# Feed-forward weight quantization with seven stage buffers, earlier signs, later squares, and a sum of squares on GpSimd

### What is the reference?

```python
def rmsnorm(x):
    return x * jax.lax.rsqrt(jnp.mean(x * x, axis=-1, keepdims=True) + EPS)
def activation_quant(x):
    scale = 127.0 / jnp.clip(jnp.max(jnp.abs(x), axis=-1, keepdims=True), 1e-05, None)
    return jnp.clip(jnp.round(x * scale), -128, 127) / scale
def weight_quant(w):
    scale = 1.0 / jnp.clip(jnp.mean(jnp.abs(w)), 1e-05, None)
    return jnp.clip(jnp.round(w * scale), -1, 1) / scale
def bitlinear(x, w):
    return jnp.einsum('bsd,hd->bsh', activation_quant(rmsnorm(x)), weight_quant(w))
gate = jax.nn.silu(bitlinear(x, w_gate))
up = bitlinear(x, w_up)
ffn = bitlinear(gate * up, w_down)
x = _layernorm(x + ffn)
```

### Which lines change?

Pieces get seven stage buffers: the three old ones and four in memory that is free at that time (the ends of `h2` during the first 52 hidden tiles, the `wdq` buffers for the next ten, and, in the down part, the right halves of tiles of `h2` that are rounded already). Signs go into a ring of four fp8 tiles, where there were two bf16 ones, and ScalarE takes them three hidden tiles ahead (VectorE stays two tiles ahead). ScalarE squares the `h` of a tile after the Silu of the next tile, and VectorE takes the largest one tile later. In all blocks the sum of squares goes from VectorE to GpSimd. The stores of the final output stand in GpSimd's program among the sums of the next block. What is loaded and stored is the same, 512 KB a piece.

```diff
@@ -830,7 +830,7 @@
     gtr = [sb(fst, f"gtr{i}", [128, QB], F32) for i in range(2)]
     sqc = [sb(fst, f"sqc{i}", [128, QB], F32) for i in range(2)]
     stg = [sb(fst, f"stg{i}", [128, 1024], F32) for i in range(3)]
-    sgn = [sb(fst, f"sgn{i}", [128, 1024], BF16) for i in range(2)]
+    sgn = [sb(fst, f"sgn{i}", [128, 1024], FP8) for i in range(4)]
     wgu = [sb(fst, f"wgu{i}", [128, 2 * D], FP8) for i in range(3)]
     wdq = [sb(fst, f"wdq{i}", [128, 4096], FP8) for i in range(2)]
     gsc = sb(fst, "gsc", [128, NT], F32)
@@ -851,12 +851,12 @@
         return h2v[:, f:f + 5:4, 256:512]
 
...
-    d_stg, d_ws = [sem(f"d_stg{i}") for i in range(3)], [sem(f"d_ws{i}") for i in range(3)]
+    d_stg, d_ws = [sem(f"d_stg{i}") for i in range(7)], [sem(f"d_ws{i}") for i in range(3)]
...
-    sq_d, ac_d, st_mm, cb_ev = sem("sq_d"), sem("ac_d"), sem("st_mm"), sem("cb_ev")
+    sq_d, ac_d, ax_d, st_mm, cb_ev = sem("sq_d"), sem("ac_d"), sem("ax_d"), sem("st_mm"), sem("cb_ev")
     qm_d = sem("qm_d")
     tk_v, tk_q, ln_v, ln_q = sem("tk_v"), sem("tk_q"), sem("ln_v2"), sem("ln_q2")
     q_d, dn_b, dn_g, z_d, o_d = sem("q_d"), sem("dn_b"), sem("dn_g"), sem("z_d"), sem("o_d")
@@ -869,6 +869,28 @@
             return w.ap()[k // 4, :, (k % 2) * 1024:(k % 2 + 1) * 1024]
         return wd_h.ap()[(k - 256) // 4, :, (k % 4) * 1024:(k % 4 + 1) * 1024]
 
+
+
+
+    K1, K2, K3 = 4 * 52, 4 * 62, 264
+
+    def stage_no(k):
+        return k % 7 if k < K1 else (k - K1) % 5 if k < K2 else (k - K2) % 3 if k < K3 else (k - K3) % 7
+
+    STAGE_NO = [stage_no(k) for k in range(384)]
+    STAGE_PREV = [max([j for j in range(k) if STAGE_NO[j] == STAGE_NO[k]], default=-1) for k in range(384)]
+    STAGE_USE = [STAGE_NO[:k + 1].count(STAGE_NO[k]) for k in range(384)]
+
+    def stage(k):
+        r = STAGE_NO[k]
+        if r < 3:
+            return stg[r][:].rearrange("p (i c) -> p i c", i=4)
+        if k < K1:
+            return h2[:, (50 + 2 * r) * 512:(52 + 2 * r) * 512].rearrange("p (i c) -> p i c", i=4)
+        if k < K2:
+            return wdq[r - 3][:].bitcast(F32).rearrange("p (i c) -> p i c", i=4)
+        return h2v[:, 4 * (r - 3):4 * (r - 3) + 4, 256:512]
+
     def piece_scale(k):
         return 2 if k >= 256 else (0 if k % 4 < 2 else 1)
 
@@ -881,9 +903,12 @@
     def f_sync(sync):
         load_input(sync, 0)
         for k in range(384):
-            if k >= 3:
-                sync.wait_ge(tn_d, k - 2)
-            sync.dma_start(out=stg[k % 3][:], in_=piece_src(k)).then_inc(d_stg[k % 3], 16)
+            if STAGE_PREV[k] >= 0:
+                sync.wait_ge(tn_d, STAGE_PREV[k] + 1)
+            if k >= K3 and STAGE_NO[k] >= 3:
+                sync.wait_ge(q_d, 16)
+            sync.dma_start(out=stage(k), in_=piece_src(k).rearrange("p (i c) -> p i c", i=4)
+                           ).then_inc(d_stg[STAGE_NO[k]], 16)
         for b in range(1, NQB):
             sync.wait_ge(u_mm, NFH * b)
             load_input(sync, b)
@@ -930,6 +955,7 @@
                 t.then_inc(u_mm, 1)
 
             tensor.wait_ge(ac_d, NFH * (b + 1))
+            tensor.wait_ge(ax_d, NFH * (b + 1))
             if b == 0:
                 tensor.wait_ge(gb_ev, 1)
             else:
@@ -974,35 +1000,42 @@
 
     def f_scalar(scalar):
         def sign_piece(k):
-            scalar.wait_ge(d_stg[k % 3], 16 * (k // 3 + 1))
+            scalar.wait_ge(d_stg[STAGE_NO[k]], 16 * STAGE_USE[k])
             if k == 0:
                 scalar.wait_ge(f0_v, 2)
-            if k >= 2:
-                scalar.wait_ge(tn_d, k - 1)
+            if k >= 4:
+                scalar.wait_ge(tn_d, k - 3)
             s = piece_scale(k)
-            scalar.activation(sgn[k % 2][:], stg[k % 3][:], AF.Sign, bias=wsc[:, 3 + s:4 + s]).then_inc(sg_d, 1)
-
-        for k in range(8):
+            scalar.activation(sgn[k % 4][:].rearrange("p (i c) -> p i c", i=4), stage(k), AF.Sign, bias=wsc[:, 3 + s:4 + s],
+                              saturate=False).then_inc(sg_d, 1)
+
+        def square(i):
+            scalar.wait_ge(h2_d, i + 1)
+            if i >= 2:
+                scalar.wait_ge(ac_d, i - 1)
+                scalar.wait_ge(ax_d, i - 1)
+            scalar.activation(sqc[i % 2][:], h2v[:, i % NFH, :], AF.Square).then_inc(sq_d, 1)
+
+        for k in range(12):
             sign_piece(k)
         for b in range(NQB):
             for ht in range(NFH):
                 i = b * NFH + ht
-                if b == 0:
-                    nk = 4 * (ht + 2)
-                    for k in range(nk, min(nk + 2, 264)):
-                        sign_piece(k)
+                nk = 4 * (ht + 3)
                 scalar.wait_ge(g_ev, i + 1)
                 scalar.activation(gtr[i % 2][:], gtr[i % 2][:], AF.Silu).then_inc(si_d, 1)
                 if b == 0:
+                    for k in range(nk, min(nk + 2, 264)):
+                        sign_piece(k)
+                if ht > 0:
+                    square(i - 1)
+                if b == 0:
                     for k in range(nk + 2, min(nk + 4, 264)):
                         sign_piece(k)
-                scalar.wait_ge(h2_d, i + 1)
-                if i >= 2:
-                    scalar.wait_ge(ac_d, i - 1)
-                scalar.activation(sqc[i % 2][:], h2v[:, ht, :], AF.Square).then_inc(sq_d, 1)
-                if b > 0 and ht == 1:
+                if b > 0 and ht == 2:
                     scalar.wait_ge(ln_v, b)
                     scalar.sqrt(lnv[:, 16:20], lnv[:, 12:16]).then_inc(ln_q, 1)
+            square(b * NFH + NFH - 1)
             scalar.wait_ge(tk_v, b + 1)
             scalar.sqrt(ftm[:, 24:32], ftm[:, 0:8]).then_inc(tk_q, 1)
             if b == 0:
@@ -1012,10 +1045,39 @@
         scalar.sqrt(lnv[:, 16:20], lnv[:, 12:16]).then_inc(ln_q, 1)
 
     def f_gpsimd(gpsimd):
-        for ht in range(NFH):
+        def accumulate(b, ht):
+
+            i = b * NFH + ht
+            gpsimd.wait_ge(sq_d, i + 1)
+            if i > 0:
+                gpsimd.wait_ge(ac_d, i)
+            if ht == 0:
+                if b > 0:
+                    gpsimd.wait_ge(st_mm, b)
+                gpsimd.tensor_copy(ssum[:], sqc[i % 2][:]).then_inc(ac_d, 1)
+            else:
+                gpsimd.tensor_tensor(ssum[:], ssum[:], sqc[i % 2][:], OP.add).then_inc(ac_d, 1)
+
+        def store_gate_up(ht):
             gpsimd.wait_ge(tn_d, 4 * (ht + 1))
             gpsimd.dma_start(out=wgu_h.ap()[ht], in_=wgu[ht % 3][:]).then_inc(d_ws[ht % 3], 16)
+
+        def store_out(gm):
+            b, m = divmod(gm, 4)
+            gpsimd.wait_ge(o_d, gm + 1)
+            for n in range(4):
+                gpsimd.dma_start(out=out_h.ap()[gm * 128:(gm + 1) * 128, n * 512:(n + 1) * 512].rearrange(
+                    "p (e c) -> p e c", e=2), in_=zf(n, m)).then_inc(d_out, 16)
+
+        store_gate_up(0)
         for b in range(NQB):
+            for ht in range(NFH):
+                if b == 0 and ht + 1 < NFH:
+                    store_gate_up(ht + 1)
+                accumulate(b, ht)
+                if b > 0 and ht in (2, 3):
+                    for m in (2 * ht - 4, 2 * ht - 3):
+                        store_out(4 * b - 4 + m)
             for n in range(4):
                 if b == 0:
                     for J in range(n * 8, n * 8 + 8):
@@ -1029,13 +1091,8 @@
                     gpsimd.dma_start(out=h2v[:, f:f + 4, 256:512],
                                      in_=x2sp_h.ap()[b * 512:(b + 1) * 512, c:c + 256].rearrange(
                                          "(m p) c -> p m c", p=128)).then_inc(d_x2[n % 2], 16)
-            for m in range(4):
-                gm = b * 4 + m
-                gpsimd.wait_ge(o_d, gm + 1)
-                for n in range(4):
-                    gpsimd.dma_start(out=out_h.ap()[gm * 128:(gm + 1) * 128,
-                                                    n * 512:(n + 1) * 512].rearrange("p (e c) -> p e c", e=2),
-                                     in_=zf(n, m)).then_inc(d_out, 16)
+        for m in range(4):
+            store_out(4 * (NQB - 1) + m)
         gpsimd.wait_ge(d_out, 16 * 64)
 
     def f_vector(vector):
@@ -1055,19 +1112,18 @@
                     vector.wait_ge(d_wds[J % 2], 16 * (J // 2))
             vector.wait_ge(sg_d, k + 1)
             s = piece_scale(k)
-            vector.scalar_tensor_tensor(dst, stg[k % 3][:], wsc[:, 3 + s:4 + s], sgn[k % 2][:],
-                                        OP.is_gt, OP.min, saturate=False).then_inc(tn_d, 1)
-
-        def accumulate(b, ht):
+            vector.scalar_tensor_tensor(dst.rearrange("p (i c) -> p i c", i=4), stage(k), wsc[:, 3 + s:4 + s],
+                                        sgn[k % 4][:].rearrange("p (i c) -> p i c", i=4), OP.is_gt, OP.min, saturate=False).then_inc(tn_d, 1)
+
+        def largest(b, ht):
+
             i = b * NFH + ht
             vector.wait_ge(sq_d, i + 1)
             if ht == 0:
-                vector.tensor_copy(ssum[:], sqc[i % 2][:])
```

(14 more changed lines are left out.)

### Where does the old version spend its time?

One profiled execution on the slowest core, in us unless ns is written; L12 is line 12 of the kernel. 1 busy time (PEld: TensorE's weight loads), 2 busy tenths in 40 slices (PEclk: granted clock), 3 DMA queues, 4 the chain that ended last, 5 costly groups with the idle time before them and its releaser, 6 DMA issues.

```text
span 5609.7 us, 66091 instructions; the slowest of 8 cores (5547.9 to 5609.7 us)
## 1 busy us (share of the span) xinstructions
PE 4503.1 (80%) x20340; PEld 1972.8 (35%) x20340; DVE 2871.8 (51%) x4703; ACT 2053.3 (37%) x2711; POOL 290.0 (5%) x352
## 2 busy tenths in 40 slices
PE   6885668768768885666765666999899998999997
PEld 2332333323323332222222222444344443444433
DVE  2455657667757854555555744433514335143351
ACT  5454546457647773444444233211002110011100
POOL 1243000000000000000000000000000000000001
PEclk8997788889889997888887788999999999999998
DMA  8674453353353335666667577322223222232222
GB/s 276 186 218 152 120 188 100 104 171 106 95 183 103 107 99 183 207 206 207 206 206 206 147 228 233 105 76 75 83 102 107 78 79 79 102 106 78 73 91 82
DMA packets 220198, 778.39 MB, mean 139 GB/s; under 512 B 27969, under 2 KB 44497, under 8 KB 210386
## 3 DMA queue, kind: packets, MB, share of 16 engines
q1 hardware_dynamic: 133234, 463.71, 27.1%
q10 hardware_dynamic: 59904, 218.13, 13.1%
q0 software_dynamic: 26720, 92.31, 4.4%
HBM read 673.37 MB, written 100.66 MB: 138 GB/s over the span
## 4 chain that ended last, share of the span: by engine, by line
PE 34%; DMA 10%; DVE 7%; issue 5%; ACT 4%; POOL 0%; DVEq 0%; ACTq 0%; SPq 0%; POOLq 0%
PE psU L928 12%; PE psG L920 12%; PE psD L963 10%; DMA stg<-w_up 4%; ACT sgn L983 4%; DMA stg<-w_down 4%; DVE wgu L1058 2%; DMA stg<-w_gate 1%; DVE wdq L1058 1%; DVE ssum L1069 1%; DVE h L1151 1%; DVE smax L1070 1%; DVE h L1186 1%; DVE sqc L1183 0%; DMA h<-x_spill 0%
## 5 line engine op out<-in xcount | busy, mean ns | idle before, releaser
L928 PE MATMUL psU<-xqTb,wgu 128*128 128x512 bf16 x4096 | 1023.9, 408 | 221.9 <-DVE h L1151 219.4
L963 PE MATMUL psD<-wdq,h 128*128 128x512 fp8e4 x4096 | 962.2, 396 | 143.0 <-DVE wdq L1058 73.9
L920 PE MATMUL psG<-xqTb,wgu 128*128 128x512 bf16 x4096 | 933.4, 381 | 39.4 <-DVE gtr L1143 27.9
L714 DVE TENSOR_REDUCE mtp<-psA 128x1 f32<-128x512 f32 (+3 forms) x1280 | 729.6, 607 | 247.7 <-PE psA L511 144.6
L928 PEld LDWEIGHTS psU<-xqTb,wgu 128*128 128x128 fp8e4 x4096 | 420.0, 104 | 794.1 <-issue 382.5
L963 PEld LDWEIGHTS psD<-wdq,h 128*128 128x128 bf16 x4096 | 409.2, 101 | 700.3 <-issue 265.4
L637 ACT ACTIVATE pT<-psS 128x1024 bf16<-128x1024 f32 (+3 forms) x640 | 556.4, 893 | 265.0 <-PE psS L531 99.7
L920 PEld LDWEIGHTS psG<-xqTb,wgu 128*128 128x128 fp8e4 x4096 | 400.6, 98 | 535.3 <-issue 66.1
L983 ACT ACTIVATE sgn<-stg,wsc 128x1024 bf16<-128x1024 f32 x384 | 432.5, 1140 | 386.0 <-DMA stg<-w_down 203.9
L148 ACT ACTIVATE pp_stg<-pp_stg 128x1024 f32<-128x1024 f32 x384 | 403.4, 1051 | 275.7 <-DMA pp_stg<-w_gate 143.5
L1058 DVE SCALAR_TENSOR_TENSOR wgu<-stg,wsc,sgn 128x1024 fp8e4<-128x1024 f32 x256 | 323.8, 1284 | 344.0 <-ACT sgn L983 343.8
(11 more groups left out here) (158 smaller groups left out, 3727.9 us busy)
## 6 DMA issues: line engine op xcount, KB each, us to landing
wgu<-wgu_tern SPq DMA_DIRECT2D x192, 512.0 KB, 3.3
pp_stg<-w_gate ACTq DMA_DIRECT2D x128, 512.0 KB, 5.1
pp_stg<-w_up ACTq DMA_DIRECT2D x128, 512.0 KB, 4.0
pp_stg<-w_down ACTq DMA_DIRECT2D x128, 512.0 KB, 4.4
stg<-w_gate SPq DMA_DIRECT2D x128, 512.0 KB, 5.1
stg<-w_up SPq DMA_DIRECT2D x128, 512.0 KB, 5.2
stg<-w_down SPq DMA_DIRECT2D x128, 512.0 KB, 5.8
wdq<-wd_tern SPq DMA_DIRECT2D x96, 512.0 KB, 3.3
```

The lines of the kernel that those rows point to most:

```text
L714: vector.tensor_reduce(mtp[u % 2][:, col:col + 1], psA[a % 2][:, 0:w], AX.X, OP.max).then_inc(a_ev, 1)
L920: t = tensor.matmul(psG[i % 2][:], wgu[i % 3][:, kc * 128:(kc + 1) * 128], xqv[:, kc], start=(kc == 0), stop=(kc == 15))
L928: t = tensor.matmul(psU[i % 2][:], wgu[i % 3][:, D + kc * 128:D + (kc + 1) * 128], xqv[:, kc], start=(kc == 0), stop=(kc == 15))
L963: t = tensor.matmul(psD[m][:], h2q(ht)[:, m * 128:(m + 1) * 128], wdq[J % 2][:, hh * 512:(hh + 1) * 512], start=(ht == 0), stop=(ht == NFH ...
```

### What were the times without the change?

| what | value |
|---|---|
| time, median of 2 runs | 5610.21 us (5566.28 to 5654.14) |
| profiled execution | 5611.21 us |
| its span on the slowest core | 5609.7 us |
| spans of the eight cores | 5547.9 to 5609.7 us |
| TensorE (PE) busy | 4503.1 us, 80% |
| VectorE (DVE) busy | 2871.8 us, 51% |
| ScalarE (ACT) busy | 2053.3 us, 37% |
| GpSimd (POOL) busy | 290.0 us, 5% |
| mean data rate of the slowest core | 139 GB/s |

### What happened to the run time?

The kernel now needs 5.9% less time.

The changed kernel takes 5257.32 us (median of 11 executions, 5250.46 to 5395.14), beside 5673.84 us for the kernel before in the same series (median of 10, 5566.28 to 5751.87); the ratio is 0.941, with a 95% interval of 0.933 to 0.948. It is faster by about 6%.

The account below looks back on a forecast made before the run. The prediction took a ring of loads to hold block 0, with the transport binding once it was cut: 5610 - 200 (hidden tiles) - 45 (down groups) + 5 (tails) = 5370 us, between 5270 and 5500 us.

Parts of the forecast that it names:

- One ring, where there were two: Hidden tiles of block 0: with three stage buffers, loads wait for VectorE's pieces; seven buffers and early signs cut this.
- That the transport binds afterwards: Hidden tiles of block 0: with loads no longer held back, moving 2.62 MB a tile sets the time, 9.5 us at 276 GB/s.
- The size of the hidden tile: Block 0, feed-forward: a tile falls from 12.7 to 9.6 us, 3.1 us for each of 64 tiles, 200 us.
- The down groups: Down part of block 0: about 24 groups of 11.8 us gain 1.8 us each, 45 us, becoming bound by the transport.
- The forecast's 240 us: Whole kernel: net gain from 200 us in hidden tiles and 45 us in down groups, less 5 us of tails.
- the forecast's 5610 us: Whole kernel: the starting time before the change, from which the gains were taken to reach 5370 us.
- That loads cut into rows of 1 KB could be slower: Block 0 loads: less moved than with 4 KB rows; at 195 GB/s, 13.4 us a tile, kernel about 5660 us; slower: 0.04.
- eight cores together stop at 206 GB/s: Block 0 loads: eight cores together cannot draw more than the present rate; part of the slower case, chance 0.04.
- 5 us of tails: GpSimd's sum of squares: a tail behind the last square costs 1 us or so a block, 5 us in all.
- The forecast of no effect in blocks 1 to 3: Blocks 1 to 3: PE-bound, so one POOL operation of 1.34 us fits into their tile of 7 us.

### Why the forecast held in its direction and in most of its mechanism, and where it missed

**The main cause.** In block 0 each hidden tile was held by two rings that share VectorE's work on the weight pieces. One went through the transfers: with three stage buffers a load was asked for only after VectorE had finished the piece three before. The other went through the engines: ScalarE's square waited for `h`, the next signs stood behind that square, VectorE waited for those signs, and the next `h` stood behind VectorE's pieces. The change opens both. With three buffers and all the rest changed the hidden tiles took 734.8 us; with seven buffers alone 728.3 us; with both 587.0 us, from 834.1. Seen from the changed kernel, giving back the three buffers costs 148 us there and giving back the old order of signs, squares and sums 141 us; from the kernel before, either part alone brings about 100. In the kernel before, the second ring had a wait of the first one inside it (timeline: start, duration, instruction; idle before):

```profile
2339.43 0.68 DVE L1151 TENSOR_TENSOR h<-psU,gtr 128x512 f32<-128x512 f32 x1
...
2348.48 1.15 ACT L983 ACTIVATE sgn<-stg,wsc 128x1024 bf16<-128x1024 f32 x1 [1.60 <-DMA stg<-w_up]
...
2352.13 0.68 DVE L1151 TENSOR_TENSOR h<-psU,gtr 128x512 f32<-128x512 f32 x1
```

`h` came every 12.70 us, with 1.60 us of waiting for a load between; with seven buffers alone it came every 11.15 us with no such wait. No matmul stands in this chain: TensorE's granted clock rose from 0.86 to 0.98 of full speed in the stretch from 2300 to 2700 us, but before the change TensorE waited 122 of these 400 us for `h`, so its lower clock is not what made the tile long.

In the down groups only the first ring exists. There a usual core (median of the eight) took 382 us before, 380 with three buffers and all the rest changed, 301 with seven buffers alone, and 303 with the full change. Hidden tiles and down groups together are the whole of the 333 us by which a usual core's span fell.

**One ring, where there were two: incomplete.** The forecast saw one ring, that of the loads, and took seven buffers and early signs as two cuts in it. It took ScalarE to wait for loads, from a row of the page that gives 386.0 us of idle time before the signs; but the 203.9 us of it that the row puts down to loads are loads of `w_down`, in the down groups. In the hidden tiles, from 2300 to 2700 us, ScalarE waited 107.6 us for `h`, 68.7 us for the scaled gate and 47.6 us for loads. With the buffers alone a tile still took 11.1 us. The later squares, which the forecast does not mention, belong to what opened the second ring. The forecast time did not suffer from this, since the change opened both rings.

**That the transport binds afterwards: right.** The forecast said that once its ring was cut the transfers would bind. The changed kernel's DMA engines are 96% busy in the stretch from 2300 to 2700 us, at 296 GB/s. With half of the bytes of each load left out and all work kept, the kernel took 5137 to 5166 us instead of about 5257, and a tile 7.5 us instead of 8.8; VectorE was then busy 396 of 400 us. The HBM Reference page of the Trainium skill, section Specifications, gives about 358 GB/s for each core when both cores of a pair stream; the highest mean over 400 us on any core of these runs is 324 GB/s, with the store moved one tile ahead and the DMA engines 99% busy, so over such a stretch that figure was not reached.

**The size of the hidden tile: mis-sized.** The forecast took 9.6 us a tile, from the 276 GB/s that the same core moved in the first 140 us of the trace, and got 200 us for 64 tiles; measured were 8.8 us in the steady stretch and 247 us. That stretch was not a full transport: its DMA engines were only 8 tenths busy. The same stretch of the kernel before gives the better estimate, from its two last numbers (busy share and GB/s):

```profile
2300.00:2700.00 400.00, 269.14 (x998) 105.84 (x999) 233.39 (x252) 174.18 (x189) 17.00 (x32) 0.86 0.69 206
```

206 GB/s at a share of 0.69 make 299 GB/s at a full share, and 2.62 MB at that rate 8.8 us, which is what was measured. That it fits so well is partly luck: the changed kernel's tile is also held up by late stores (below), and with these gone the rate rose to 315 GB/s at a share of 0.98 and the tile fell to 8.3 us. So the estimate was some 7% low.

**The down groups: mis-sized, and some left out.** The forecast gave 45 us, 1.8 us for each of the last 24 groups. On the profiled cores the last 24 groups gained 80 us (288.8 to 209.0 us), 3.3 us each, at 311 GB/s; on a usual core about 60 us (267 to 207), 2.5 us each. The first eight, which the forecast gave nothing, gained 26 us more (121.2 to 95.3 us; 115 to 97 on a usual core). VectorE rounds `h` there, and its waits for signs between its roundings fell from 25.8 to 1.7 us. With half of every load left out these eight still took 97 us, so the transfers do not bind them.

**The sum.** The forecast's 240 us were 361 us on the profiled cores and 333 us on a usual one. The time of 5257.32 us lies 13 us under the lower bound of the range of 5270 to 5500 us, with 5370 us as the likeliest; the ratio of 0.941 to the forecast's 5610 us would be 5277 us, just inside.

**That loads cut into rows of 1 KB could be slower: not borne out.** Packets of under 2 KB rose from 44,497 to 79,313 (pages of the kernel before and of the changed kernel); the more are the loads of the down part into `h2`. The third line is the stretch from 3000 to 3140 us of the changed kernel:

```profile
DMA packets 220198, 778.39 MB, mean 139 GB/s; under 512 B 27969, under 2 KB 44497, under 8 KB 210386
DMA packets 246316, 778.44 MB, mean 148 GB/s; under 512 B 27969, under 2 KB 79313, under 8 KB 236498
...
DMA packets 24816, 43.57 MB, mean 311 GB/s; under 512 B 1338, under 2 KB 18485, under 8 KB 24807
```

Three quarters of its packets are under 2 KB, and the rate is as high as among the 4 KB rows of the hidden tiles. Nor did eight cores together stop at 206 GB/s.

**The sum on GpSimd: a cost that the forecast had not seen.** It took the sum to cost nothing but 5 us of tails. With the sum put back on VectorE, one execution took 5227.8 us instead of about 5257, and the hidden tiles 557.7 us instead of 587.0. GpSimd's program had the store of a tile's weights behind a sum, and the sum behind a square that ScalarE now makes one tile later. The store was ready and went out only after the sum: on average (hidden tiles 8 to 49) 12.1 us after VectorE's last piece of its tile, where it went out after 0.5 us with the sum on VectorE and after 5.1 us with the store moved one tile ahead (changed kernel, POOL: start, duration, instruction; idle before), and VectorE waited for it to land:

```profile
2512.10 1.25 POOL L1059 TENSOR_TENSOR ssum<-ssum,sqc 128x512 f32<-128x512 f32 x1 [7.82 <-ACT sqc L1017]
2513.31 0.57 POOL L1063 DMA_DIRECT2D wgu_tern<-wgu  x1
```

```profile
2521.24 1.28 DVE L1115 SCALAR_TENSOR_TENSOR wgu<-stg,wsc,sgn 128x1024 fp8e4<-128x1024 f32 x1 [1.41 <-DMA wgu_tern<-wgu]
```

With the store moved one tile ahead in GpSimd's program and the sum left there, these waits (72 us in 400) vanished, and the kernel took 5228.3 us where the changed one took 5254.5 to 5258.2 us on the same chip. That is one execution of it, but its trace shows the same 557 us of hidden tiles as with the sum on VectorE, and from the first gate matmul to the first down matmul its slowest core (571.0 us) was faster than the fastest of the changed kernel beside it (582.6 us). The forecast of no effect in blocks 1 to 3 held: 2105.3 and 2102.7 us.

How the 141 us of the engines' ring divide between the signs made earlier, the squares made later and the moved sum was not tried.

### What carries over to other kernels?

Where an engine waits for a buffered load, look for a second ring through the engines' programs before pricing more buffers: here each of two rings alone held the tile at 11.1 us, and only opening both reached the transport's 8.8 us. Estimate a full transport from the rate divided by the busy share of the stretch in question, not from the highest rate of another; here that came within 7%. Hold the slowest core's trace against the other cores before pricing a stage from it: in the down groups it was 28 us off the usual. When work moves to an engine that also issues transfers, put the transfers ahead of it in that engine's program.

### What did the runs show of the hardware?

GpSimd's addition and VectorE's ternary operation, both with two f32 or fp8 sources in SBUF, hold each other up. In the run with half loads, where VectorE has no idle time to hide it, a pair of ternary operations took 3.48 us beside a sum and 2.47 us without, and GpSimd's addition 2.37 us instead of 1.25. So the move saved VectorE an addition of 0.6 us a tile and cost it up to 1.0. It is seen with `smax` too, at the end of the hidden tiles of the changed kernel. Where GpSimd begins first, VectorE's operation takes 1.75 us instead of 0.69; where VectorE begins first, it takes 0.69 us and GpSimd's 1.78 instead of 1.25:

```profile
2822.59 1.25 POOL L1059 TENSOR_TENSOR ssum<-ssum,sqc 128x512 f32<-128x512 f32 x1 [1.89 <-ACT sqc L1017]
2822.64 1.75 DVE L1126 TENSOR_TENSOR smax<-smax,sqc 128x512 f32<-128x512 f32 x1
...
2826.00 0.69 DVE L1126 TENSOR_TENSOR smax<-smax,sqc 128x512 f32<-128x512 f32 x1 [0.40 <-ACT sqc L1017]
2826.03 1.78 POOL L1059 TENSOR_TENSOR ssum<-ssum,sqc 128x512 f32<-128x512 f32 x1 [2.19 <-ACT sqc L1017]
```

The one that begins later ends later by about what is left of the other. The SBUF — State Buffer page of the Trainium skill, section "SBUF: two separate sides", says that VectorE and GpSimd share a port pair under an exclusive lock, and that a VectorE operation with two SBUF inputs contends for it against a GpSimd operation that reads SBUF; these rows agree, with 1.0 to 1.1 us lost to an addition of 1.25 us. In the changed kernel VectorE has waits into which a sum can fall, and its ternary operation averaged 1.33 to 1.39 us from 2300 to 2700 us; it averaged 1.28 us with the sum on VectorE and 1.52 us with half loads.
